# Two attentions as straight code, with their first K and Q packs loaded ahead in the projection

### Which function is being tuned?

```python
def xattn(query, key, value):                 # query: layernorm(x), key = value = ctx
    q = (query @ Wq.T + bq).reshape(B, -1, 16, 16); k = (key @ Wk.T + bk)...; v = (value @ Wv.T + bv)...
    attn = softmax(einsum('bqhd,bkhd->bhqk', q, k) * scale)
    return einsum('bhqk,bkhd->bqhd', attn, v).reshape(B, -1, 256) @ Wo.T + bo
x = x + xattn(layernorm(x), ctx, ctx)         # x: 8 x 512 x 256, ctx: 8 x 1601 x 256
def ffn(x):                                   # x: layernorm(x)
    h = x + attention(rmsnorm(x, g1))         # 16 heads, rotary, causal, 512 x 512
    return h + moe(rmsnorm(h, g2))            # top 2 of 8 experts, hidden 704
x = x + ffn(layernorm(x))
```

### What was edited?

The loop over units 1 to 28 becomes a Python loop, so that all 32 units are straight code on SyncE, TensorE, VectorE and ScalarE, in both attentions (GpSimd keeps its loop). K and Q packs and V tiles are allocated ahead of the projection. SyncE issues the packs of units 0, 1 and 2 in the projection: in the context's, after the stores of the first three chunks of the last sequence; in the self attention's, one after its stores of turn 10 and two after those of turn 11 of 13. GpSimd sets the rows of ones at the start of the projection, but for the fourth pack of the cross attention. V is loaded where it was. The weights of gate and up are allocated on the right side of SBUF.

```diff
         p.clear()
 
 
-def turns(eng, steps, parts):
+def turns(eng, steps, parts, last=()):
 
 
     deep = max(lag for lag, _ in parts)
@@ -171,6 +171,9 @@
         for lag, part in parts:
             if t - lag < steps:
                 part(t - lag)
+        for at, part, n in last:
+            if steps + at == t:
+                part(n)
 
...
 
+                def step_and_packs(st, later):
+                    step(st, later)
+                    if later is None and not st.tokens:
+                        if st.item == 0:
+                            for item in range(CHUNKS):
+                                sp.wait_ge(sent[item], SENT * (batches - 1))
+                            sp.wait_ge(sent[CHUNKS], SENT * (batches - 1))
+                        if st.item < 3:
+                            packs.load_kq(sp, Unit(0, st.item))
+
                 for c in range(ITEMS):
                     load(Step((0, c)))
-                steps(sp, step, ahead=ITEMS)
+                steps(sp, step_and_packs, ahead=ITEMS)
                 for s in v_sent:
...
+BUFS = 4
+class Unit:
+    def __init__(self, i, r):
+        self.i, self.r = i, r
+        self.n = i * 4 + r
+        self.batch = i + r // GROUPS
+        g = r % GROUPS
+        self.heads = slice(g * GH, (g + 1) * GH)
+        self.columns = slice(g * GR, (g + 1) * GR)
+        self.odd = r % 2
+        self.buf = r % BUFS
+    def next(self, d):
+        return Unit(self.i, self.r + d)
+    def loads(self, bufs):
+        return self.i * (4 // bufs) + self.r // bufs + 1
+class Packs:
+    def __init__(self, nc, stack, q_parts, k_parts, v_rows, kv, causal):
+        self.nc, self.kv, self.causal = nc, kv, causal
+        self.q_parts, self.k_parts, self.v_rows = q_parts, k_parts, v_rows
+        self.p = Prog(nc, stack, "att_self_" if causal else "att_cross_")
+        self.vbufs = 4 if causal else 2
+        self.kp, self.qp = [], []
+        for _ in range(BUFS if causal else BUFS - 1):
+            self.add_pack(self.p)
+        self.va = [self.p.sb(f"v_tiles{i}", [P, -(-kv // P), GH, VW]) for i in range(self.vbufs)]
+        self.ones_set = self.p.sem("ones_set")
+        self.kq_in = [self.p.sem(f"kq_in{i}") for i in range(BUFS)]
+        self.v_in = [self.p.sem(f"v_in{i}") for i in range(self.vbufs)]
+    def add_pack(self, p):
+        i = len(self.kp)
+        self.kp.append(p.sb(f"k_pack{i}", [P, GH, self.kv], BF16))
+        self.qp.append(p.sb(f"q_pack{i}", [P, GH, SEQ], BF16))
+    def vbuf(self, v):
+        return v.r % self.vbufs
+    def set_ones(self, pool, first, end):
+        for kp in self.kp[first:end]:
+            self.nc.gpsimd.memset(kp[SROWS:MROWS, :, :], 1.0).then_inc(self.ones_set, 1)
+    def set_early_ones(self, pool):
+        early = len(self.kp)
+        self.set_ones(pool, 0, early)
+        pool.wait_ge(self.ones_set, early)
+        for va in self.va:
+            self.nc.gpsimd.memset(va[:, :, :, HD + 1:VW], 0.0).then_inc(self.ones_set, 1)
+            self.nc.gpsimd.memset(va[:, :, :, HD:HD + 1], 1.0).then_inc(self.ones_set, 1)
+        pool.wait_ge(self.ones_set, early + 2 * self.vbufs)
+    def load_kq(self, eng, v):
+        for r in range(PAIRS):
+            eng.dma_start(self.kp[v.buf][r * HD:(r + 1) * HD, :, :],
+                         self.k_parts[v.batch, K_PARTS[r], :, :].rearrange("(d h) n -> d h n", d=HD)[:, v.heads, :],
+                         max_dma_last_dim=self.kv * 2).then_inc(self.kq_in[v.buf], 16)
+            eng.dma_start(self.qp[v.buf][r * HD:(r + 1) * HD, :, :],
+                         self.q_parts[v.batch, Q_PARTS[r], :, :].rearrange("(d h) n -> d h n", d=HD)[:, v.heads, :],
+                         max_dma_last_dim=SEQ * 2).then_inc(self.kq_in[v.buf], 16)
+    def load_v(self, eng, v):
+        for j in range(GH):
+            src = self.v_rows[v.batch, :, v.columns.start + j * HD:v.columns.start + (j + 1) * HD]
+            if self.kv >= P:
+                eng.dma_start(self.va[self.vbuf(v)][:, 0:self.kv // P, j, 0:HD],
+                             src[0:self.kv // P * P, :].rearrange("(t p) v -> p t v", p=P))\
+                  .then_inc(self.v_in[self.vbuf(v)], 16)
+            if self.kv % P:
+                eng.dma_start(self.va[self.vbuf(v)][0:self.kv % P, self.kv // P, j, 0:HD], src[self.kv // P * P:self.kv, :])\
+                  .then_inc(self.v_in[self.vbuf(v)], 16)
...
                 for k in range(2):
                     sp.sem_inc(o_sent[k], 16)
-                for r in range(3):
-                    load_kq(Unit(0, r))
                 for r in range(VBUFS - 1):
-                    load_v(Unit(0, r))
+                    packs.load_v(sp, Unit(0, r))
                 unit(Unit(0, 0), units - 1, False)
-                with sp.Fori(0, units // 4 - 1) as i:
+                for i in range(units // 4 - 1):
                     for r in range(1, 5):
                         unit(Unit(i, r), 3)
                 for r in range(1, 4):
...
@@ -759,14 +811,9 @@
             @block.gpsimd
             def _(pool):
 
-                for k in range(BUFS):
-                    nc.gpsimd.memset(kp[k][SROWS:MROWS, :, :], 1.0).then_inc(ones_set, 1)
-                pool.wait_ge(ones_set, BUFS)
-                for k in range(VBUFS):
-                    nc.gpsimd.memset(va[k][:, :, :, HD + 1:VW], 0.0).then_inc(ones_set, 1)
-                    nc.gpsimd.memset(va[k][:, :, :, HD:HD + 1], 1.0).then_inc(ones_set, 1)
-                pool.wait_ge(ones_set, BUFS + 2 * VBUFS)
                 nc.gpsimd.memset(nm_parts[:, 3:, :], 0.0).then_inc(ones_set, 1)
+                pool.wait_ge(ones_set, BUFS - late + 2 * VBUFS + 1)
+                packs.set_ones(pool, BUFS - late, BUFS)
                 pool.wait_ge(ones_set, BUFS + 2 * VBUFS + 1)
                 LINKS = 3
...
-                turns(sp, batches, ((5, store_k), (4, store_v), (3, store_h0), (4, store_q), (2, store_x1), (0, load)))
+                def load_packs(b):
+                    sp.wait_ge(sent[0], SENT * (batches - 1))
+                    sp.wait_ge(sent[1], SENT * (batches - 2))
+                    packs.load_kq(sp, Unit(0, b))
+
+                turns(sp, batches, ((5, store_k), (4, store_v), (3, store_h0), (4, store_q), (2, store_x1), (0, load)),
+                      ((2, load_packs, 0), (3, load_packs, 1), (3, load_packs, 2)))
                 for i in range(2):
...
@@ gpsimd of project_inputs and of project_self, once each @@
+                packs.set_early_ones(pool)
...
-        project_inputs(nc, a["ctx"], a["x"], k_parts, v_rows, q_parts, keep, batches)
-        attention(nc, q_parts, k_parts, v_rows, out_rows, CTX, False, keep, units)
+        with ExitStack() as cross:
+            packs = Packs(nc, cross, q_parts, k_parts, v_rows, CTX, False)
+            project_inputs(nc, a["ctx"], a["x"], k_parts, v_rows, q_parts, keep, batches, packs)
+            attention(nc, packs, out_rows, CTX, False, keep, units)
         invert_denominators(nc, out_rows, inverse, units)
-        project_self(nc, a["x"], out_rows, inverse, x1_rows, h0_rows, q2_parts, k2_parts, v2_rows, keep, batches)
-        beside = gate_up_beside(nc, a, keep, p, units)
-        attention(nc, q2_parts, k2_parts, v2_rows, out2_rows, SEQ, True, keep, units, beside)
+        with ExitStack() as own:
+            packs = Packs(nc, own, q2_parts, k2_parts, v2_rows, SEQ, True)
+            project_self(nc, a["x"], out_rows, inverse, x1_rows, h0_rows, q2_parts, k2_parts, v2_rows, keep, batches,
+                         packs)
+            beside = gate_up_beside(nc, a, keep, p, units)
+            attention(nc, packs, out2_rows, SEQ, True, keep, units, beside)
```

More of the change, by code:

```diff
@@ L50, in __init__, with sb @@
         self.nc, self.stack, self.stage, self.sems = nc, stack, stage, []
-    def sb(self, name, shape, dt=F32):
-        return self.stack.enter_context(self.nc.sbuf_tensor(self.stage + name, shape, dt))
+    def sb(self, name, shape, dt=F32, side="left"):
+        return self.stack.enter_context(self.nc.sbuf_tensor(self.stage + name, shape, dt, side=side))
     def ps(self, name, shape, dt=F32):
@@ L220, in with_next, with project_inputs @@
         body((batches - 1, c), (batches - 1, c + ahead) if c + ahead < N else None)
-def project_inputs(nc, ctx_in, x_in, k_parts, v_rows, q_parts, keep, batches):
+def project_inputs(nc, ctx_in, x_in, k_parts, v_rows, q_parts, keep, batches, packs):
     chunks = [(o, min(SEQ, CTX - o)) for o in range(0, CTX, SEQ)]
@@ L458, in project_inputs @@
         p.clear()
-def attention(nc, q_parts, k_parts, v_rows, out_rows, kv, causal, keep, units, beside=None):
+BUFS = 4
[13 more added lines that the diff above has]
+        return self.i * (4 // bufs) + self.r // bufs + 1
@@ L468, in attention @@
+def attention(nc, packs, out_rows, kv, causal, keep, units, beside=None):
     tiles = [(t, min(P, kv - t * P)) for t in range(-(-kv // P))]
@@ L472, in attention @@
     LAG = 5
-    BUFS = 4
-    VBUFS = 4 if causal else 2
```

(35 more changed lines are left out.)

### What did one profiled run look like?

The page is one execution under the profiler, slowest core; times in us unless marked ns, Lnnn a source line. Parts: engine busy times, 40 slices in busy tenths (PEclk is TensorE's granted clock), DMA queues, the critical chain, the costliest instruction groups (busy, mean ns, idle before and its releaser), DMA issues. The chain is left out here.

```text
span 2916.9 us, 57933 instructions
## 1 busy us (share of the span) xinstructions
PE 2630.9 (90%) x14686; PEld 1338.9 (46%) x14687; DVE 1780.8 (61%) x3810; ACT 1461.8 (50%) x2957; POOL 593.5 (20%) x815
## 2 busy tenths in 40 slices
PE   6997799999999999999996785999976699999996
PEld 4665233333333333333331552555544577777774
DVE  4665788787878788787881674666634422222221
ACT  2333177676767677676776452676722022222221
POOL 2444300000000000000000563111123533333332
PEclk9999599999999999999999896999976899999998
DMA  6775945455544455554520776777656111211123
GB/s 195 227 226 183 101 49 62 53 65 65 65 57 59 52 62 65 65 65 51 64 35 24 213 225 137 156 156 155 136 171 201 32 32 32 32 32 31 31 33 77
DMA packets 494476, 274.85 MB, mean 94 GB/s; under 512 B 309248, under 2 KB 462736, under 8 KB 494064
## 3 DMA queue, kind: packets, MB, share of 16 engines
q1 hardware_dynamic: 472176, 239.83, 42.6%
q0 software_dynamic: 16192, 30.16, 5.5%
q10 hardware_dynamic: 5888, 2.24, 0.4%
HBM read 172.22 MB, written 103.31 MB: 94 GB/s over the span
## 5 line engine op out<-in xcount | busy, mean ns | idle before, releaser
L743 DVE TENSOR_REDUCE att_cross_neg_max<-att_cross_ps_s 128x1 f32<-128x401 f32 x2048 | 1030.8, 567 | 224.8 <-PE att_cross_ps_s L662 222.2
L818 ACT ACTIVATE att_cross_probs<-att_cross_ps_st 128x512 f32<-128x512 f32 (+1 forms) x1664 | 882.5, 601 | 345.0 <-PE att_cross_ps_st L681 327.0
L662 PE MATMUL att_cross_ps_s<-att_cross_k_pack,att_cross_q_pack 96*128 96x401 bf16 x2048 | 666.2, 348 | 29.9 <-DMA att_cross_q_pack<-q_parts 29.4
L681 PE MATMUL att_cross_ps_st<-att_cross_q_pack,att_cross_k_pack 99*128 99x512 bf16 (+1 forms) x1664 | 641.9, 389 | 35.1 <-issue 28.9
L696 PE MATMUL att_cross_ps_o<-att_cross_probs,att_cross_v_tiles 128*32 128x512 f32 (+1 forms) x3328 | 452.7, 617 | 0.1
L662 PEld LDWEIGHTS att_cross_ps_s<-att_cross_k_pack,att_cross_q_pack 96*128 96x128 bf16 x2048 | 203.2, 99 | 403.8 <-DVE att_cross_neg_max L743 232.8
L681 PEld LDWEIGHTS att_cross_ps_st<-att_cross_q_pack,att_cross_k_pack 99*128 99x128 bf16 (+1 forms) x1664 | 165.6, 100 | 339.6 <-ACT att_cross_probs L818 192.6
L743 DVE TENSOR_REDUCE att_self_neg_max<-att_self_ps_s 128x1 f32<-128x128 f32 (+3 forms) x512 | 221.4, 484 | 116.1 <-PE att_self_ps_s L665 113.8
L818 ACT ACTIVATE att_self_probs<-att_self_ps_st 128x256 f32<-128x256 f32 (+3 forms) x512 | 206.5, 438 | 99.0 <-PE att_self_ps_st L684 88.1
L789 POOL CAST att_cross_neg_max_parts<-att_cross_neg_max_merged 128x16 bf16<-128x16 f32 x32 | 6.3, 196 | 1192.7 <-DVE att_cross_neg_max_merged L736 1192.7
L1899 DVE COPY moe_hiddenT<-moe_ps_h 128x256 f32<-128x256 f32 x142 | 60.2, 424 | 297.1 <-PE moe_ps_h L1802 297.1
(11 more groups left out here) (222 smaller groups left out, 2971.5 us busy)
## 6 DMA issues: line engine op xcount, KB each, us to landing
att_cross_k_pack<-k_parts SPq DMA_DIRECT2D x192, 200.1 KB, 7.1
k_parts<-in_part SPq DMA_DIRECT2D x72, 256.0 KB, 3.2
in_rows<-in_ctx_dram SPq DMA_DIRECT2D x24, 512.0 KB, 4.4
v_rows<-in_v_biased SPq DMA_DIRECT2D x24, 512.0 KB, 2.9
att_cross_q_pack<-q_parts SPq DMA_DIRECT2D x192, 64.0 KB, 7.7
att_cross_v_tiles<-v_rows SPq DMA_DIRECT2D x128, 96.0 KB
att_self_k_pack<-k_parts SPq DMA_DIRECT2D x192, 64.0 KB, 2.8
att_self_q_pack<-q_parts SPq DMA_DIRECT2D x192, 64.0 KB, 3.0
```

The source lines that it names most:

```text
L662: mm = nc.tensor.matmul(ps_s[bank][:, 0:w], qp[v.buf][0:SROWS, j, q * P:(q + 1) * P], kp[v.buf][0:SROWS, j, s:s + w], start=True, stop=not ...
L681: mm = nc.tensor.matmul(ps_st[bank_of_step[s]][0:rows, q0:SEQ], kp[u.buf][0:MROWS, j, t * P:t * P + rows], qp[u.buf][0:MROWS, j, q0:SEQ], ...
L743: nc.vector.tensor_reduce(nmax[v.odd][:, j * QT + q, i:i + 1], ps_s[bank][:, 0:w], AX.X, ALU.max, negate=True).then_inc(s_read, 1)
L818: nc.scalar.activation(pr[0:rows, (u.odd * STEPS + s) % RING, q0:SEQ], ps_st[bank_of_step[s]][0:rows, q0:SEQ], ACT.Exp).then_inc(exp_done, 1)
```

### How long did it take before?

| what | value |
|---|---|
| time, median of 3 | 2909.96 us (2909.79 to 2911.29) |
| the profiled execution's own time, and its span | 2918.69 us, 2916.9 us |
| instructions | 57933 |
| busy PE / DVE / ACT / POOL | 2630.9 / 1780.8 / 1461.8 / 593.5 us |
| DVE, cross attention: maxima (L743) | 1030.8 us busy, 224.8 us idle before them, 222.2 of it for PE |
| PE busy from 382 to 529 us, units 1 to 4 of the cross attention | 146.85 of 147.00 us |
| PE busy from 1350 to 1500 us, which holds the end of the loop | 149.85 of 150.00 us |
| self attention: start of the same maxima (L743) of following units | 1825.96, 1835.96, 1845.96, 1855.96, 1866.55 ... 1907.12, 1917.12 ... 2067.20 us |
| DMA busy share, 1826 to 1860 us and 1860 to 1900 us | 0.71 and 0.86 |
| K and Q loads issued back to back by SyncE | start at 294.54, 295.01, 295.48 us, one each 0.47 us |
| instruction queues q8 and q14 | 1.64 MB and 0.98 MB |

### What was expected?

TensorE was taken to set the cross attention's pace, VectorE close behind. Gains of 60 + 1 + 16 + 4 = 81 us, less a few for slower fetches, made about 77 us: 2833 us predicted, range 2818 to 2857 us.

### What happened to the run time?

Run time went down by 1.6%.

The changed kernel takes 2864.94 us (median of 4, 2861.0 to 2866.09); the kernel before takes 2910.62 us (median of 4). The ratio is 0.9837, with a 95% interval of 0.982 to 0.9854: faster by 46 us, where 77 us were forecast. That is 1.6%, less than the 2% from which a change counts as faster in the chances of the prediction: it had given 0.02 to such an outcome. The profiled executions took 2864.85 and 2918.69 us, so the one of before was 8 us above its median; the traces differ by 53.8 us and the medians by 46.

What follows compares the result with a forecast made beforehand.

Steps and rivals of the forecast that it cites:

- Each turn of the cross attention's loop costs 10 us, 60 us in all: Cross attention: the loop of seven turns jumps back six times at about 10 us each; straight code removes about 60 us.
- Straight code is fetched fast enough: Both attentions: straight code keeps up; the opposite case adds 302 us, to about 3135 us, with slower given 0.03.
- The reserve of 4 us for slower fetches: Self attention: a few us taken off the 81 us for slower fetches beside its weight transfers, leaving about 77 us.
- With the packs loaded ahead, the cross attention starts 16 us earlier: Start of cross attention: the 16 us wait from first load (292.73 us) to TensorE's start (309.07 us) goes.
- The self attention begins when it did: Before self attention: 24 loads move K's last store from 1778.2 to about 1786 us; TensorE still begins about 1793.27 us.
- V issued earlier gives 4 us there: Start of self attention: V can be issued 8 us earlier, worth perhaps 4 us.
- The rows of ones fit into GpSimd's idle time: Start of the projections: setting the rows occupies GpSimd for under 20 us, which its idle time should absorb.

### Why the forecast size was wrong: the loop stalls were read rightly, the early packs cost instead of gaining

The forecast was 2833 us, 77 us less than before; measured were 2864.94 us, 46 us less. The main cause of the outcome is the end of the stalls at the loop's turns in the cross attention. With the loops of the other four engines put back and all else as changed (GpSimd's code stayed straight), the kernel took 2924.33 instead of 2864.94 us, 59.4 us more. Against that stands a start of the cross attention that is 9.7 us later than before, from loading three packs in the projection: with only the first of them there, the kernel took 2840.64 us.

**Each turn of the cross attention's loop costs 10 us, 60 us in all: right.** First to last exponential shrank from 1235.1 to 1175.6 us, by 59.5 us, and grew back to 1234.8 us with the loops put back. The stall is code that is fetched anew: around a turn TensorE stands idle for 2.7, 2.4, 1.7 and 1.5 us with no tile, semaphore or transfer of data to end it, and in the 12 us that hold the first three of these stretches the core's DMA engines move seven packets of instructions and nothing else, at all six turns alike. On the way the granted clock falls to the level of 1.2 GHz. The small loop of the self attention cost 1.1 us in all (its copies of the results span 303.9 us with the loops put back and 302.8 us without), and no packet of instructions was moved from 1860 to 2060 us.

The Trainium skill, page "Runtime: NRT & Kernel Launch", section "Instruction fetch mechanics", states that an engine fetches its instructions in sequence, TensorE's memory for them holding 2048, and that a taken branch whose target is not in the current window of two pages forces a fetch of the target before execution goes on. A page there is 256 instructions. Counted against that, as an estimate: the loop's body has 4 x 221 matmuls and as many weight loads in the cross attention, 1768 instructions before any wait is counted, and 4 x 97 of each in the self attention, 776. The trace agrees that the turn of the large body waits for a fetch. That the small body turns without one fits the 2048 and not a window of two pages, of 512 instructions. The instructions with their waits were not counted, nor is it shown which packet was TensorE's.

**Straight code is fetched fast enough: right.** Units of the cross attention take 36.97 us all along. In the self attention, with the DMA engines some 0.8 busy, a unit takes 9.94 instead of 10.00 us. The reserve of 4 us for slower fetches was not needed.

**With the packs loaded ahead, the cross attention starts 16 us earlier: wrong, and this is the step that failed.** It started 9.7 us later, 26 us off the forecast; the other steps are off by 4 us or less each. The forecast took the start's wait away and held the moment at which the barrier opens fixed. It counted no transfer time, though the kernel before showed it: it kept the DMA engines at a share of 1.01 in the 26 us behind the barrier, loading these packs and V. At the 110 GB/s reached there, three packs of about 1.6 MB are an estimated 44 us of transfers. Moved ahead, that work met a stretch of 30 us in which the engines were already 0.45 busy, which left 16.5 us. They went to 1.09, SyncE's issues of one load grew from 0.43 to as much as 3.36 us, and the barrier opened at 318.3 instead of 292.6 us: 13.7 us because the projection's last stores were issued later, 4.2 us because issuing them took longer, and 7.8 us because their landing did.

Three runs show it. With one pack ahead, the barrier opened at 292.3 us and the scores began at 292.8 us, which is the gain that the forecast had counted; the time, 2840.64 us, is close to the 2833 us that had been forecast for the change. With none ahead, the scores began at 307.5 us and the kernel took 2854.70 us, 10.2 us less than with three. With three ahead but behind the last store, they began at 306.0 us (2855.44 us), because SyncE reached the barrier only after 17.1 us of issuing 36 loads. Straight code has no part in the late start: with loops, the scores began at 317.0 us.

**The self attention begins when it did: right within 2 us.** From the last rotation to the first scores it takes 28.8 instead of 26.8 us. The last store of K was issued 20.3 us after the last rotation, before 11.7 us: the 24 loads ahead of it ate what the packs in place gave. The forecast saw this delay for the self attention, by the order of the queue, and did not ask the same of the cross attention.

**V issued earlier gives 4 us there: wrong.** V's loads went out as the barrier opened (1743.59 us), where before they had followed the first scores by 8.2 us. From the first scores to the last exponential the self attention took 333.7 us before and 333.1 us with V early and the loops put back, so V had held up next to nothing.

**The rows of ones fit into GpSimd's idle time: right.** Ahead of the projection for the cross attention they occupied GpSimd for 17.9 us. With the early ones in place and no pack ahead, the scores of the cross attention began at 307.5 us, before at 309.1 us.

What stays open: the profiled execution of before was 8 us slower than its median, so the 53.8 us between the traces exceed the 46 us between the medians; no stage accounts for the difference.

### What carries over to other kernels?

A load moved over a barrier into the stage ahead is free only as far as that stage has DMA time and issue time left before its last store. Compare the transfer time of what is moved with the idle share there, and move what the first work needs: here one pack gave 14 us, and three cost 10 us. A loop whose turn shows waits for issue in the trace costs that much at every turn; a loop without them, here the one of the self attention, gives next to nothing (1.1 us) when it is written out. Whether a turn fetches code can be seen in the profile's instruction queues.

### What was not expected of the hardware?

Issuing a transfer is no fixed cost, and full DMA engines alone do not raise it. In the kernel before, 36 pack loads went out behind the barrier at about 0.43 us each, though the engines were 1.06 busy from 298 to 304 us; a V load issued behind them then occupied SyncE for 20.21 us:

```profile
309.06 0.43 SPq L592 DMA_DIRECT2D att_cross_q_pack<-q_parts  x1
309.53 1.45 SPq L600 DMA_DIRECT2D att_cross_v_tiles<-v_rows  x1
311.02 20.21 SPq L604 DMA_DIRECT2D att_cross_v_tiles<-v_rows  x1
```

In the changed projection a pack load took up to 3.36 us, and three stores 5.64 instead of 1.43 us. It looks as if the issue waits once enough is queued ahead of it; no run here tests that. Either way such an issue delays also what SyncE would send next.

Writing out the self attention's loop changed a unit from 10.00 to 9.94 us even where the loop did not turn.
